# Second norm of batches 0 to 2: merge of the moments and inverse root on GpSimd, in one chain

### What is the reference?

```python
def _layernorm(x, w, b):
    mu = jnp.mean(x, axis=-1, keepdims=True)
    var = jnp.mean((x - mu) ** 2, axis=-1, keepdims=True)
    return (x - mu) * jax.lax.rsqrt(var + EPS) * w + b
...
x = x + _attn(x, ln1_w, ln1_b, conv_w, attn_w, proj_w, n_head)      # 16 heads of 8, causal
x = x + _moe(x, ln2_w, ln2_b, router_w, expert_wv, expert_proj)     # best of 4 experts for each row
```

### Which lines change?

For batches 0 to 2 VectorE signals only that the moments are there (`s_mo`). GpSimd merges the halves and finds the inverse root, in 22 instructions, each of which waits for the one before (`steps.link`), right before its normalising. The first guess is made with one multiply and add on the bits read as a number, where VectorE shifted and subtracted; three Newton steps follow, as before, each in four instructions where VectorE needed three. Batch 3 keeps VectorE's functions.

```diff
+        s_mo = sem("normal_moments_ready")
+        s_gp = sem("gpsimd_step")
...
-                    if at == (1, 2):
-                        merge()
-                    if d == 1 and 3 <= i <= 5:
-                        root(5 * i - 15, min(5 * i - 10, ROOT_STEPS), b)
+                    if at == (1, 1):
+                        dve.sem_inc(s_mo, 1)
...
-            dve.wait_ge(s_rt, b + 1)
+            dve.wait_ge(s_rt, 1)
...
+            steps = Chain(pool, s_gp)
+
+            def moments_and_root(b):
+
+                pool.wait_ge(s_mo, b + 1)
+                m0, m1, v0, v1 = (stc[:, :, c] for c in (1, 4, 2, 5))
+                y, half, t = scc[:, 1, :], hvc[:, 0, :], hvc[:, 1, :]
+                steps.link(G_.tensor_tensor(t, m0, m1, ALU.subtract))
+                steps.link(G_.tensor_tensor(t, t, t, ALU.mult))
+                steps.link(G_.tensor_scalar(t, t, 0.25, EPS, ALU.mult, ALU.add))
+                steps.link(G_.tensor_tensor(half, v0, v1, ALU.add))
+                steps.link(G_.tensor_scalar(half, half, 1.0 / D, None, ALU.mult))
+                steps.link(G_.tensor_tensor(half, half, t, ALU.add))
+                steps.link(G_.tensor_tensor(mvc[:, :, 0], m0, m1, ALU.add))
+                steps.link(G_.tensor_scalar(mvc[:, :, 0], mvc[:, :, 0], 0.5, None, ALU.mult))
+                steps.link(G_.tensor_scalar(y.bitcast(U32), half.bitcast(U32), -0.5, ROOT_START - 2.0 ** 31, ALU.mult, ALU.add))
+                steps.link(G_.tensor_scalar(half, half, 0.5, None, ALU.mult))
+                for _ in range(3):
+                    steps.link(G_.tensor_tensor(t, y, y, ALU.mult))
+                    steps.link(G_.tensor_tensor(t, t, half, ALU.mult))
+                    steps.link(G_.tensor_scalar(t, t, -1.0, 1.5, ALU.mult, ALU.add))
+                    steps.link(G_.tensor_tensor(y, t, y, ALU.mult))
+
...
             def normal(b):
-                pool.wait_ge(s_rt, b + 1)
+                moments_and_root(b)
                 if b > 0:
                     pool.wait_ge(s_scat, 16 * CH * b)
```

### What does the profiler show before the change?

The page is one execution under the profiler, slowest core; times in us unless marked ns, Lnnn a source line. Parts: engine busy times, 40 slices in busy tenths (PEclk is TensorE's granted clock), DMA queues, the critical chain, the costliest instruction groups (busy, mean ns, idle before and its releaser), DMA issues.

```text
span 881.5 us, 16478 instructions
## 1 busy us (share of the span) xinstructions
PE 744.4 (84%) x6104; PEld 432.5 (49%) x6104; DVE 613.5 (70%) x1428; ACT 420.4 (48%) x582; POOL 163.4 (19%) x158
## 2 busy tenths in 40 slices
PE   2667885798999999999999999999999841999992
PEld 1643662445455544644554545454544331566661
DVE  4667477687888888697787796787793242376675
ACT  2111103602676666666566656566657810455550
POOL 4203402310000000202013202022211313023333
PEclk9787997855999999999999999899999955999997
DMA  4011401543066311221222320321000202312200
GB/s 138 1 48 53 138 0 30 174 131 50 2 122 111 63 24 32 52 36 18 51 42 61 51 48 7 50 55 47 2 3 2 74 0 78 90 32 73 67 20 24
DMA packets 21898, 46.30 MB, mean 53 GB/s; under 512 B 5545, under 2 KB 14684, under 8 KB 19776
## 3 DMA queue, kind: packets, MB, share of 16 engines
q1 hardware_dynamic: 18912, 37.94, 19.0%
q0 software_dynamic: 2656, 6.31, 2.1%
q10 hardware_dynamic: 256, 1.05, 0.4%
HBM read 28.62 MB, written 15.95 MB: 51 GB/s over the span
## 4 chain that ended last, share of the span: by engine, by line
PE 67%; DVE 19%; issue 6%; ACT 3%; POOL 2%; DMA 1%; SPq 1%; POOLq 0%; DVEq 0%; ACTq 0%
PE ps L763 14%; PE ps L833 13%; PE ps L992 7%; PE ps L806 7%; DVE mx L1363 6%; PE ps L636 6%; PE ps L710 4%; DVE mxb L1363 4%; PE ps L1011 3%; PE ps L773 3%; PE ps L880 2%; PE ps L813 2%; DVE hc L1321 2%; PE ps L669 1%; PE ps L896 1%
## 5 line engine op out<-in xcount | busy, mean ns | idle before, releaser
L1144 ACT ACTIVATE pT<-ps 128x1024 f32<-128x1024 f32 (+1 forms) x320 | 283.0, 938 | 145.0 <-PE ps L813 101.4
L1363 DVE TENSOR_REDUCE mx<-ps 128x1 f32<-128x512 f32 (+2 forms) x448 | 266.2, 647 | 76.8 <-PE ps L763 44.9
L763 PE MATMUL ps<-ks,qs 64*128 64x512 f32 (+3 forms) x768 | 215.1, 444 | 21.6 <-DVE mx L1363 14.5
L763 PEld LDWEIGHTS ps<-ks,qs 64*128 64x128 f32 x768 | 101.7, 196 | 161.0 <-DVE mx L1363 103.2
L833 PE MATMUL ps<-pT,vs 128*32 128x512 f32 (+3 forms) x1536 | 160.5, 506 | 0.2 <-ACT oT L1100 0.2
L806 PE MATMUL ps<-qs,ks 64*128 64x512 f32 (+3 forms) x768 | 125.4, 391 | 5.0 <-ACT turned_c L1125 1.7
L1363 DVE TENSOR_REDUCE mxb<-ps 128x2 f32<-128x256 f32 (+2 forms) x192 | 106.8, 598 | 15.6 <-PE ps L773 11.2
L806 PEld LDWEIGHTS ps<-qs,ks 64*128 64x128 f32 x768 | 69.5, 191 | 17.5 <-ACT pT L1144 9.2
L1694 POOL COPY vs<-v_all 128x288 f32<-128x288 f32 x16 | 7.3, 462 | 361.3 <-PE ps L833 361.2
L992 PE MATMUL ps<-w_exp,hT_t 128*128 x140 | 67.6, 606 | 1.5 <-ACT hT_t L1183 1.5
L773 PE MATMUL ps<-eye_b,mask_k 64*128 64x64 bf16 (+1 forms) x768 | 68.8, 210 | 0.0
(11 more groups left out here) (206 smaller groups left out, 816.1 us busy)
## 6 DMA issues: line engine op xcount, KB each, us to landing
qs<-q_parts SPq DMA_DIRECT2D x60, 128.0 KB
ks<-k_parts SPq DMA_DIRECT2D x120, 64.0 KB
h_row<-h_sorted SPq DMA_DIRECT2D x35, 128.5 KB, 2.1
q_parts<-part SPq DMA_DIRECT2D x8, 512.0 KB
k_parts<-part SPq DMA_DIRECT2D x8, 512.0 KB
xt<-in_L_attn_x_dram SPq DMA_DIRECT2D x4, 512.0 KB, 4.5
w_exp<-in_L_ffn_expert_wv_dram SPq DMA_DIRECT2D x4, 512.0 KB, 8.7
w_exp<-n_L_ffn_expert_proj_dram SPq DMA_DIRECT2D x4, 256.0 KB, 9.5
```

The costliest lines, as they stand in the source:

```text
L763: last = mm(ps[:, ring_bank(n, 2 * k + r), a * nk:(a + 1) * nk], qs[g][rows(h, KZ), h // 2, t * P:(t + 1) * P], ks[g][rows(h, KZ), h // 2, ...
L1144: A(pT[k % 4][:, 0:w].rearrange("p (r q) -> p r q", r=2), ps[:, pair:pair + 2, 0:w // 2], ACT.Exp, scale=SCALE).then_inc(s_ex, 1)
L1363: V.tensor_reduce(to[:, heads[0] % 2, at:at + m, col], ps[:, ring_bank(n, idx), 0:m * nk].rearrange("p (h k) -> p h k", h=m), AX_X, ALU.ma ...
```

### How long did it take before?

| what | value |
|---|---|
| time, median of 3 runs | 883.93 us (880.7 to 885.78) |
| profiled execution: time, span in the profile | 883.53 us, 881.5 us |
| TensorE busy | 744.4 us, 84% |
| VectorE busy | 613.5 us, 70% |
| ScalarE busy | 420.4 us, 48% |
| GpSimd busy | 163.4 us, 19% |
| chain that ended last, by engine | TensorE 67%, VectorE 19%, issue 6%, ScalarE 3%, GpSimd 2% |
| busy from 389 to 400 us (batch 0) | TensorE 9.93, VectorE 10.43, GpSimd 1.77 of 11.00 us |

### What was predicted before the run?

The prediction took TensorE to set the pace, fed by VectorE's row maxima. It took 1.2 us off for each of three batches, 3.6 us in all, from 883.9 us, and predicted 880.5 us, range 876.5 to 886.5.

### Faster or slower?

New time over old: 0.9898, so faster.

The kernel after takes 874.35 us (median of 4 runs, 873.43 to 875.79), the kernel before 883.72 us in the same comparison. The ratio is 0.9898, 95% interval 0.9865 to 0.9931. In a second comparison it was 874.11 us (7 runs, 869.64 to 879.54) against 883.07 us (11 runs), ratio 0.9910, interval 0.9882 to 0.9939. So the change is worth about 9 us by the medians, 1%.

A forecast was written before the change was run, and what follows sets the result against it.

The forecast's parts named there:

- the mechanism: Batches 0 to 2: the inverse root sits between VectorE's row maxima, which feed TensorE through a short ring of banks.
- TensorE can get back only what it lost: Batches 0 to 2: TensorE regains only its waits for the maxima, 1.2 us for each batch, 3.6 us in all.
- few tenths: Each of batches 0 to 2: perhaps a few tenths of a us more, where the maxima spaced out TensorE's matmuls.
- the idle term: TensorE's visible idle while it waits for the maxima: 1.07 us per batch to be regained.
- GpSimd has the room: GpSimd's 22 dependent steps take 7 to 9 us; batch 2 allows 9.7 us before TensorE waits at its old pace.
- The way to a slower kernel: GpSimd steps of 0.6 us: 13.2 us chain, TensorE idle about 3.5 us each batch, about 894 us; slower by over 0.5%: 0.19.
- nothing outside these stretches: No gain beyond the stretches of batches 0 to 2, since batch 3 keeps its work on VectorE.

### Why was the prediction too small?

**The main cause.** VectorE's nineteen small steps a batch (merge of the moments and inverse root, 57 instructions in all) stood between the row maxima that TensorE needs to go on. With them gone, the maxima come earlier and TensorE loses no time there. When VectorE's steps were put back into spare tiles, with GpSimd's chain still in place, the kernel took 881.55 us against 882.95 us of the kernel before (ratio 0.9994, interval 0.9959 to 1.0028): no gain that can be measured was left. Compared at the same granted clock, the part from the start of the attention to the last row count of batch 2 takes 439.5 us after and 445.6 us before, 6.1 us or 2.0 us for each batch.

**Right: the mechanism.** The prediction said that the root's pieces delay the maxima and that TensorE waits for these through its ring of three banks. That is what the runs show. TensorE's waits of 0.31 and 0.76 us in batch 0 vanish with the steps, and return, as 0.33 and 0.77 us, when the steps return.

**Wrong: "TensorE can get back only what it lost: 1.07 us of visible idle per batch, and perhaps a few tenths more".** This is the step that failed; it made 1.2 us for each batch, 3.6 us in all, where the runs show 2.0 us for each batch, 6.1 us in all. Measured from start to start of the same matmuls in batch 0, the stretch with the root fell from 11.21 to 9.38 us, by 1.83 us: 0.79 us at the first piece of the root, 0.76 at the second, 0.20 at the third, 0.08 at the merge. At the first piece the idle column shows 0.31 us of the 0.79, because a lone matmul was booked as busy for 0.48 us while its partner still waited for a bank. Over the three batches, at the same clock, 3.6 us came out of TensorE's idle time and another 2.5 us out of rows that count as busy, with the same 4337 matmuls. So the idle term, 1.07 us a batch, was about right (1.2 measured), and the term that was mis-sized is the "few tenths" for matmuls spaced out by the maxima: 0.13 us a batch in the sum of 1.2, 0.8 us measured. The Trainium skill's "Perfetto Trace Analysis" says in the note under its title that for judging how close a kernel is to its roofline, matmul busy time "is a bad metric, because matmuls are pipelined". The rows here give another reason to mistrust it, that busy time can hold waits, so that the idle time between matmuls is too small a measure of what a wait cost: 1.07 us visible, 1.83 us real.

**Right: GpSimd has the room.** The prediction allowed a chain of 9.7 us in batch 2 before TensorE would wait, and estimated 7 to 9 us. The 22 steps took 6.41 us, 0.29 us each, a little less than estimated, and in batch 2 the normalised rows were done at 660.95 us, 2.4 us before TensorE read them at 663.32. The way to a slower kernel, 0.6 us a step, did not come about. In the Trainium skill, "GPSIMD Engine Reference", section "Elementwise — side-by-side cycle accounting", an instruction on this engine passes two software dispatch hops before it runs. The traces here do not separate these hops; they show 0.20 us for an instruction on 8 values a partition, and 0.08 us or so until the next one starts.

**Wrong in part, cause open: "nothing outside these stretches".** The 6.1 us alone would have brought the kernel to about 877.8 us, inside the range of 876.5 to 886.5. What took it below is a surplus: the medians show 9 us, the located gain is 6. The nearest suspect was TensorE's clock. In the profile of before it stands at its lower level (1.2 GHz) for 3.5 to 7 us behind the router's small matmuls of all three batches, in the first profile of after behind those of one batch only. But a second profile of after shows it low in all three, so the change does not do away with it; and with most of the router's matmuls left out of both kernels, the clock was at its full level (1.00) through the attention in all four profiles, and the distance of the medians was still 9 us over 17 and 10 runs (5.7 us in one round, 9.7 us in the other). So the clock behind the router's matmuls is not shown to explain it. In the three pairs of profiles with alike clock in the attention, the spans differ by 3.9 us (881.5 against 877.6 us), and with the products left out by 7.1 and 6.7 us (872.7 against 865.6, 875.2 against 868.5 us); the parts ahead of the attention and behind it show no steady difference.

The surplus may also be smaller than it looks. By the means of the runs whose mean granted clock is on record (58 and 11) the distance is 8.5 us. In both kernels the executions with the higher clock were on the whole the faster ones, by about 3 us for each 0.01. An estimate at equal mean clock, from straight lines through these runs, is 7.4 us, give or take 1.5 (95%); with the products left out it is 7.6 us, give or take 1.5. So 1 to 3 us are open, close to the scatter of the runs. Whether they go with VectorE's steps is not shown: the interval of the run with the steps put back is wider than that.

### What carries over to other kernels?

Small dependent instructions on an engine that feeds the pacing one cost what they delay there, which can be more than what the pacing engine shows as idle: compare the same instructions from start to start, with and without the wait, or between a stretch that has the extra work and one that doesn't. Before a chain is moved to an idle engine, take the date at which its result is read and the date at which its inputs are there; here a slower chain (22 steps in 6.41 us on GpSimd for 19 steps of about 0.2 us on VectorE) cost TensorE nothing, since it ended between the two. When two profiles are compared, look at the granted clock of each stretch first, and pair profiles whose clock is alike.

### What did the runs show of the hardware?

TensorE's clock behind the same small matmuls can be low in one execution and not in another. In the profiles of before and after the router's 16 matmuls of batch 0 began at 420.00 and 420.02 us, after ten microseconds of matmuls at nearly the same times; from 422.3 to 425.8 us the granted clock was 0.51 in the first, and 1.00 in the second. The weighting that follows began at 427.19 us in the first and at 425.95 us in the second, so this one stretch cost about 1.25 us. The Trainium skill ("TensorE: Matmul & The Clock Gate", part 1) says that the moment at which the clock rises varies from run to run with the same kernel. The traces agree: in the two profiles of before the products of batch 0 began at 420.00 and 419.70 us, and the clock, which had fallen behind them in both, was back at 1.00 from 425.8 us in the first and from about 430.4 us in the second. Whether it falls at all varies too: behind the products of batch 0 the clock stayed at 1.00 in the first profile of after, and was 0.53 from 422.3 to 425.8 us in the second profile of the same kernel.

A GpSimd instruction on 128 x 8 values took 0.20 to 0.26 us and started its successor 0.29 us after its own start, against about 0.17 and 0.20 us on VectorE. From start to start of dependent steps that is a factor of about 1.45; the eight normalising instructions of 128 x 128 values took 0.79 us each on GpSimd and 0.34 us on VectorE.
